# Softmax attention of two batches: where the second batch's projection stands, and in which banks

## What was changed

The projection of the second batch, the first batch's later values and its second parts become one list of 56 steps, spread over the 84 first maxima. Values and the second batch's turns use the three banks of the scores in turn; all parts, the first batch's first ones too, use the one bank of the sums. The subtraction for the low half becomes a step of its own ("low"), so that it can stand later in VectorE's list than the part in TensorE's. The counters of scores and sums start behind these 48 and 16 uses.

```diff
 def first_keys():
     for t in range(TB + 2):
         if t < TB:
             yield ("norm", 0, t)
+        g, i = divmod(t - 2, GT)
+        if g >= 1 and i == 1:
+            yield ("low", 0, g - 1, 0)
+            yield ("stack", 0, g - 1)
         if t >= 2:
             yield ("turn", 0, t - 2)
-        g, i = divmod(t - 2, GT)
         if g >= 0 and i == GT - 1:
             yield ("parts", 0, g, 0)
-            if g:
-                yield ("stack", 0, g - 1)
+    yield ("low", 0, IC - 1, 0)
     yield ("stack", 0, IC - 1)
+
+def amid_maxima():
+    for t in range(GT, TB):
+        yield ("value", 0, t)
+    for g in range(IC):
+        yield ("parts", 0, g, 1)
+    for g in range(IC):
+        for t in range(g * GT, (g + 1) * GT):
+            yield ("turn", 1, t)
+        for o in range(KD):
+            yield ("parts", 1, g, o)
+        for t in range(g * GT, (g + 1) * GT):
+            yield ("value", 1, t)
...
-def project_steps(b):
-    for g in range(IC):
-        for t in range(g * GT, (g + 1) * GT):
-            yield ("norm", b, t)
-            yield ("turn", b, t)
-        for o in range(KD):
-            yield ("parts", b, g, o)
-        for t in range(g * GT, (g + 1) * GT):
-            yield ("value", b, t)
...
 def plan():
...
-    late = iter([("value", 0, t) for t in range(GT, TB)] + [("parts", 0, g, 1) for g in range(IC)])
+    late, count = amid_maxima(), TB - GT + IC + 2 * TB + KD * IC
+    normal, owed = 0, None
     for m in range(MPU + LEAD):
         if m > MPU and m % MPU == BEHIND:
             yield ("extremes", m // MPU - 1)
         yield ("max", m)
-        if m % 4 == 3:
-            yield from itertools.islice(late, 1)
+        if owed and m > owed[0]:
+            yield owed[1]
+            owed = None
+        for what in itertools.islice(late, (m + 1) * count // (MPU + LEAD) - m * count // (MPU + LEAD)):
+            if what[0] == "parts":
+                if owed:
+                    yield owed[1]
+                owed = m + 1, ("low", *what[1:])
+            if what == ("value", 0, TB - 1):
+                yield ("norm", 1, 0)
+                normal = 1
+            yield what
+            if what[0] == "turn" and normal < TB:
+                yield ("norm", 1, normal)
+                normal += 1
+    if owed:
+        yield owed[1]
...
     for u in range(UNITS):
...
         if ic == 0:
-            if g == NG - 1:
-                yield from aside
...
-        if (g, ic) == (0, 1) and b + 1 < nb:
-            aside = project_steps(b + 1)
...
-            if jt > 0:
-                yield from itertools.islice(aside, 1)
...
 def bank(key):
-    return spare[use[key] % 4]
+    if in_sums(key):
+        return po
+    return st[use_st[key] % 3] if in_scores(key) else spare[use[key] % 4]
...
 # TensorE
 def free(key):
+    if in_sums(key):
+        if use_po[key]:
+            e.wait_ge(*ot_ok(use_po[key]))
+        return
+    if in_scores(key):
+        if use_st[key] >= 3:
+            e.wait_ge(*exp_ok(use_st[key] - 2))
+        return
     k = use[key]
     if k >= 4:
         e.wait_ge(*pm_free[k % 4](k // 4))
...
 # VectorE
-if kind == "parts":
+if kind == "low":
     b, g, o = at
     i = part_buffer(b, g, o)
     e.wait_ge(*part0(part_number(b, g, o) + 1))
-    e.tensor_tensor(PART[i][:, 1, :], bank(what), PART[i][:, 0, :].bitcast(F32),
-                    ALU.subtract).then_inc(*pm_free[use[what] % 4].up)
+    e.tensor_tensor(PART[i][:, 1, :], po, PART[i][:, 0, :].bitcast(F32),
+                    ALU.subtract).then_inc(*ot_ok.up)
```

More of the change, by code:

```diff
@@ L1981, in fourth, with halves_done, sums_read @@
                     return j >= LAST and i == HG - 1
+                IN_SCORES, IN_SUMS = 3 * TB, 2 * KD * IC
                 def score_number(j, i):
-                    return j * HG + i - max(j - LAST, 0)
+                    return IN_SCORES + j * HG + i - max(j - LAST, 0)
                 def exps_before(j):
-                    return j * HG - max(j - LAST, 0)
+                    return IN_SCORES + j * HG - max(j - LAST, 0)
+                def halves_done(n):
+                    return IN_SUMS + n
+                def sums_read(u):
+                    return IN_SUMS + u
                 def stacked(n):
@@ L2013, in plan @@
                         yield ("max", m)
-                        if m % 4 == 3:
-                            yield from itertools.islice(late, 1)
+                        if owed and m > owed[0]:
[15 more added lines that the diff above has]
+                        yield owed[1]
                     m = MPU + LEAD
-                    aside = iter(())
                     for u in range(UNITS):
@@ L2059, in plan, with in_scores, in_sums, read_up @@
                         yield ("wo", nb - 1, t)
-                use = {}
-                for what in plan():
-                    if what[0] in ("turn", "parts", "value", "extremes", "max", "tail", "ao", "wo") or (
+                def in_scores(what):
+                    return what[0] == "value" or what[0] == "turn" and what[1] == 1
+                def in_sums(what):
+                    return what[0] == "parts"
+                use, use_st, use_po = {}, {}, {}
+                for what in plan():
+                    if in_scores(what):
+                        use_st[what] = len(use_st)
+                    elif in_sums(what):
+                        use_po[what] = len(use_po)
+                    elif what[0] in ("turn", "extremes", "max", "tail", "ao", "wo") or (
                             what[0] == "score" and fourth(*what[1:])):
                         use[what] = len(use)
+                assert len(use_st) == IN_SCORES and len(use_po) == IN_SUMS
                 def bank(key):
-                    return spare[use[key] % 4]
+                    if in_sums(key):
+                        return po
+                    return st[use_st[key] % 3] if in_scores(key) else spare[use[key] % 4]
                 def read(key):
-                    return pm_free[use[key] % 4](use[key] // 4 + 1)
+                    if in_sums(key):
+                        return ot_ok(use_po[key] + 1)
+                    return exp_ok(use_st[key] + 1) if in_scores(key) else pm_free[use[key] % 4](use[key] // 4 + 1)
                 def made(key):
-                    return pm_in(use[key] + 1)
+                    if in_sums(key):
+                        return pv_ok(use_po[key] + 1)
+                    return st_ok(use_st[key] + 1) if in_scores(key) else pm_in(use[key] + 1)
+                def read_up(key):
+                    return exp_ok.up if in_scores(key) else pm_free[use[key] % 4].up
                 with nc.Block() as block:
@@ L2088, in _ @@
                             kind, *at = what
-                            if kind == "parts":
+                            if kind == "low":
                                 b, g, o = at
                                 col, i = b * L + g * GW, part_buffer(b, g, o)
-                                e.wait_ge(*read(what))
+                                e.wait_ge(*read(("parts", *at)))
                                 e.dma_start(parts[:, o * P:(o + 1) * P, col:col + GW].rearrange("s p n -> p s n"),
@@ L2103, in _ @@
                                 if n >= 2:
-                                    e.wait_ge(*st_ok((n - 1) * IC * SPU))
+                                    e.wait_ge(*st_ok(IN_SCORES + (n - 1) * IC * SPU))
                                 for dst, which in ((KS[n % 2], KEY), (QS[n % 2], QRY)):
@@ L2141, in _ @@
                                     m = e.transpose(ps[:, k * P:(k + 1) * P], XN[n % 2][:, k * P:(k + 1) * P], ident[:])
-                                m.then_inc(*pm_in.up)
+                                m.then_inc(*(st_ok if in_scores(what) else pm_in).up)
                             if kind == "parts":
@@ L2149, in _ @@
                                                  start=(k == 0), stop=(k == KD - 1))
-                                m.then_inc(*pm_in.up)
+                                m.then_inc(*pv_ok.up)
                             if kind == "value":
@@ L2156, in _ @@
                                                  wqkv1T[:, k, :], start=(k == 0), stop=(k == KD - 1))
-                                m.then_inc(*pm_in.up)
+                                m.then_inc(*st_ok.up)
                             if kind == "max":
@@ L2181, in _ @@
                                     e.wait_ge(*max_in[u % 2](3 * (u // 2) + 3))
-                                if s == 0:
+                                if j == i == 0:
                                     e.wait_ge(*ones_in(4 * NPR))
@@ L2200, in _ @@
                                     e.wait_ge(*read(("value", b, TB - 1)))
-                                    if u:
-                                        e.wait_ge(*ot_ok(u))
+                                    e.wait_ge(*ot_ok(sums_read(u)))
                                 e.wait_ge(*exp_ok(exps_before(j + 1)))
@@ L2213, in _ @@
```

(10 more changed lines are left out.)

## The computation

```python
def _L1_attn_ref(x, W_qkv, W_o):
    b, n, _ = x.shape
    qkv = (x @ W_qkv.T).reshape(b, n, H, DH).transpose(0, 2, 1, 3)
    score = jax.nn.softmax(jnp.einsum('bhif,bhjf->bhij', qkv, qkv) / SQRT_D, axis=-1)
    attn = jnp.einsum('bhij,bhjf->bihf', score, qkv)
    out = attn.reshape(b, n, F) @ W_o.T
    return out
...
x = x + _L1_attn_ref(_layernorm(x, axis=-1), L1_attn_W_qkv, L1_attn_W_o)
```

## Baseline

| what | number |
|---|---|
| median of 3 runs | 3185.69 us |
| the profiled execution's own time | 3204.12 us |
| its span | 3202.2 us |
| TensorE matmuls busy (PE) | 3038.3 us, 95% of the span |
| VectorE busy (DVE) | 2448.9 us, 76% |
| ScalarE busy (ACT) | 2059.7 us, 64% |
| granted clock, 1525 to 1540 us / 1540 to 1560 us / 1560 to 1580 us | 0.87 / 0.50 / 1.00 |
| PE and DVE busy, 1510 to 1525 us (15 us) | 13.12 us and 13.05 us |
| PE and DVE busy, 1660 to 1760 us (100 us) | 99.46 us and 85.99 us |
| PE and DVE busy, 2400 to 2600 us (200 us) | 198.66 us and 197.61 us |
| one copy of a part's high half (ACT, L2258), one subtraction for its low half (DVE, L2312) | 598 ns, 692 ns |

### Its profile

The page is one execution under the profiler, slowest core; times in us unless marked ns, Lnnn a source line. Parts: engine busy times, 40 slices in busy tenths (PEclk is TensorE's granted clock), DMA queues, the critical chain, the costliest instruction groups (busy, mean ns, idle before and its releaser), DMA issues. The chain is left out here.

```text
span 3202.2 us, 62378 instructions
## 1 busy us (share of the span) xinstructions
PE 3038.3 (95%) x24516; PEld 2015.1 (63%) x24516; DVE 2448.9 (76%) x4832; ACT 2059.7 (64%) x3769; POOL 540.1 (17%) x606
## 2 busy tenths in 40 slices
PE   7999979987999989997999999999999999998998
PEld 6899968776889978994344333334433333344998
DVE  7433467965533369995988999999999999993987
ACT  5544534444644546652578888887888888877665
POOL 3322225544322132220000000000000000000222
PEclk9999989998999999998899999999999999999999
DMA  4211120001211020002402102030303030000000
GB/s 130 83 40 40 45 75 2 2 1 54 81 52 42 27 60 1 1 1 68 67 28 45 25 13 31 5 38 2 42 2 42 2 42 2 2 2 2 14 19 23
DMA packets 60962, 100.45 MB, mean 31 GB/s; under 512 B 7632, under 2 KB 44160, under 8 KB 57984
## 3 DMA queue, kind: packets, MB, share of 16 engines
q1 hardware_dynamic: 54144, 78.62, 11.2%
q0 software_dynamic: 6528, 17.83, 1.8%
HBM read 65.36 MB, written 30.93 MB: 30 GB/s over the span
## 5 line engine op out<-in xcount | busy, mean ns | idle before, releaser
L2320 DVE TENSOR_REDUCE smxp<-psum 128x1 f32<-128x512 f32 x2048 | 1258.2, 681 | 30.1 <-PE psum L2167 28.8
L2277 ACT ACTIVATE spr<-psum 128x512 f32<-128x512 f32 x2048 | 1114.3, 596 | 218.1 <-PE psum L2191 171.7
L2167 PE MATMUL psum<-sks,sqs 48*128 48x512 f32 x2048 | 763.0, 453 | 4.8 <-DVE spart L2312 3.0
L2191 PE MATMUL psum<-sqs,sks 50*128 50x512 f32 x2048 | 753.0, 452 | 0.0
L2208 PE MATMUL psum<-spr,sv 128*32 128x256 f32 x8192 | 657.9, 392 | 11.9 <-ACT sot L2286 8.6
L2167 PEld LDWEIGHTS psum<-sks,sqs 48*128 48x128 f32 x2048 | 311.9, 186 | 417.8 <-issue 392.1
L2208 PEld LDWEIGHTS psum<-spr,sv 128*32 128x32 f32 x8192 | 163.0, 108 | 380.9 <-ACT spr L2277 292.6
L2191 PEld LDWEIGHTS psum<-sqs,sks 50*128 50x128 f32 x2048 | 302.4, 186 | 16.0 <-issue 9.3
L1849 POOL MEMSET fhqb<- 128x64 f32 x3 | 0.3, 153 | 1484.2 <-POOLq L2077 1484.2
L531 PE MATMUL psum<-w_a,hsa_hi 128*128 128x256 f32 (+1 forms) x1088 | 200.1, 282 | 1.3 <-DVE hsa_lo L781 0.7
L531 PE MATMUL psum<-w_b,hsb_hi 128*128 128x256 f32 (+1 forms) x1088 | 198.6, 281 | 1.5 <-DVE hsb_lo L781 1.4
(11 more groups left out here) (419 smaller groups left out, 5930.6 us busy)
## 6 DMA issues: line engine op xcount, KB each, us to landing
sks<-q_parts SPq DMA_DIRECT2D x42, 256.0 KB, 9.3
sqs<-q_parts SPq DMA_DIRECT2D x42, 256.0 KB, 19.9
q_parts<-spart SPq DMA_DIRECT2D x16, 512.0 KB, 2.7
f_routed_a<-yoa SPq DMA_DIRECT2D x9, 512.0 KB, 2.9
f_routed_b<-yob SPq DMA_DIRECT2D x9, 512.0 KB, 2.9
x<-in_L_attn_x_dram SPq DMA_DIRECT2D x8, 512.0 KB, 7.3
yoa<-in_L_ffn_w_dram SPq DMA_DIRECT2D x16, 256.0 KB
xga<-f_sorted_a SPq DMA_DIRECT2D x8, 512.0 KB, 3.8
```

The costliest lines, as they stand in the source:

```text
L2167: e.matmul(bank(what), QS[n % 2][rows, pr, q0:q0 + P], KS[n % 2][rows, pr, jc * GW:(jc + 1) * GW], start=True, stop=True, tile_position=(H ...
L2191: e.matmul(out, KS[n % 2][rows, pr, jt * P:(jt + 1) * P], QS[n % 2][rows, pr, ic * GW:(ic + 1) * GW], start=True, stop=True, tile_position ...
L2277: e.activation(PR[j % 2][:, HEAD[i], :], src, ACT.Exp, scale=float(DH) ** -0.5).then_inc(*done.up)
L2320: e.tensor_reduce(out[:, pr, i, jc, a:a + 1], bank(what), AX.X, ALU.max).then_inc(*pm_free[use[what] % 4].up)
```

## Expected

TensorE and VectorE were taken as nearly level in the main loop, TensorE the limit beside the second batch's projection. Loop -37, first maxima +35, half clock -6 sum to -8 us, so 3178 us, range 3160 to 3195 us.

## Timing with the edit

The edit cost 0.54% of the run time.

The changed kernel takes 3203.56 us (median of 10 runs, 3197.34 to 3211.64), the kernel before beside it 3185.54 us (10 runs, 3179.91 to 3195.56). The ratio is 1.0054, with a 95% interval of 1.0038 to 1.0070: the change costs about 18 us.

What follows compares the result with a forecast made beforehand.

Steps and rivals of the forecast that it cites:

- the loop: Main loop: the second batch's projection, with TensorE the limit beside it, moves out, giving back about 37 us.
- the first maxima: Stretch ahead of the first scores: TensorE's room doesn't hold all the moved work; 90 us, 35 us more than before.
- a stretch at half clock behind them: After the first maxima, until 1560 us: a fuller TensorE should end the half clock, saving about 6 us.
- The 12 parts: In the first maxima: 12 parts of 2.0 us sharing one bank, about 33 us.
- The wait for the bank: Parts amid the first maxima: each following part waits for ScalarE's copy and VectorE's subtraction; included in the 33 us.
- The turns: In the first maxima: 16 turns at VectorE's pace, with a normalisation beside the maxima, about 21 us.
- the strongest way to the other side: First maxima: single bank and alternating limits stretch them to some 105 us, pauses lower the clock; about 3207 us, chance 0.10.
- overlap across the phases: In the first maxima: overlap between values, turns and parts takes some off their summed times, no size given; 90 us taken.
- 28 values: In the first maxima: 28 values of about 1.1 us on TensorE, each beside one and a half maxima, some 36 us.

## Afterwards

### Why the prediction was wrong

The forecast was 3178 us, from three terms: the loop gives back 37 us, the first maxima grow by 35 us to 90 us, and a stretch at half clock behind them vanishes, 6 us. Measured were 3203.56 us, 0.54% above the kernel before.

**The main cause.** The first maxima, the stretch of 84 row maxima ahead of the first scores into which the work was moved, grew from 56.4 to 118.5 us (115.0 us in a second profile), while the loop gave back 37 us. TensorE waits seven times, 10.9 us in all, for the one bank that the parts now share, and its granted clock falls to half, in the pauses of the turns in both profiles and in those for the bank in one of the two. Both were shown by taking them away. With a second bank for the parts the stretch took 102.2 us; with useless matmuls in the pauses, and the parts still in one bank, 106.7 us at full clock although TensorE did more; with the second bank and useless matmuls ahead of the turns, 93.75 us. This last kernel took 3178.1 us, 0.9966 of the kernel before (0.9944 to 0.9989), beside 3202.81 us of the unaltered changed kernel. So about 37 us of the growth are the moved work itself, and the other 21 to 25 us are the waits and the clock.

**The loop: right.** From the first score on the kernel before needs 1397.2 us, of which about 6.6 us are the cost of half clock (15.4 us in which one group of eight matmuls of the sums follows the other after 2.16 us in place of 1.24 us). Where the clock stayed up, the changed kernel needed 1354.0 us. That is 36.6 us less at equal clock, against 37 us forecast.

**The step that failed: the parts, and the clock inside the first maxima.** The 12 parts, 2.0 us each and all in one bank, were put at about 33 us; they took 52.6 us (48.5 us in the second profile). The wait for the bank was named and priced too low, and half clock was not in the sum at all: with the second bank a part and its maxima take 2.35 us, so 12 take 28.1 us; the seven waits add 10.9 us; the remaining 13.6 us are mostly half clock, at which a part takes 3.75 us instead of 1.98 us. The turns came out at 23.5 us against about 21 us. The prediction did name this course as the strongest way to the other side, with 105 us for the stretch, a falling clock and about 3207 us, and gave a kernel slower by over 0.5% a chance of 0.10. (Its terms give 3199 us for 105 us; the rest had no price of its own. Nor did the 90 us hold anything for overlap across the phases: 36, 21 and 33 us are 90 us already.)

**The values, too small by 6 us.** 28 values were put at 36 us and took 42.4 us: a value and its share of maxima takes 1.49 us. Two maxima take TensorE 0.44 us from the start of the first to what follows, and one alone takes 0.43 us, so a list that goes two, one, two, one pays for the lone ones in full. The Trainium skill, page TensorE: Matmul & The Clock Gate, section Part 3: Packing small matmuls — row/col tiling, says that matmuls in different row groups of the array run at the same time; the trace agrees, since the second maximum of a pair, in the other 64 rows, costs 0.01 us. The stretch before was also read as 55 us, from a timeline that was cut at 1489 us; TensorE's first maximum is at 1488.21 us, which makes it 56.4 us.

**The clock: the other way inside the first maxima, and not steady behind them.** It was forecast that a fuller TensorE would lose the half clock behind the first maxima. The stretch became longer, not denser: TensorE is idle for 17 of its 118.5 us, as it was for 7 of 56.4 us before, and the granted clock is 0.81 on average, at 0.50 for 17 us on end in the first group's turns and parts, where it was 0.93 before. Behind the first score, 24 us ran at half in one execution of the changed kernel and none in another, so there the forecast gain came in one of the two. The Trainium skill, page TensorE: Matmul & The Clock Gate, section A second HAM failure mode: psum-queue depth-cycling, tells of a kernel whose TensorE idles briefly again and again as it goes round its banks, and whose clock goes down and up for it. By that rule many short pauses are enough. The trace agrees in part: the clock fell though the longest pause for the bank was 2.07 us, but in the second profile it stayed at 1.00 through the first four parts with the same three pauses.

**What was left out.** The stage ahead of the first maximum became 6 us shorter (29.5 to 23.4 us). The subtraction of a part was moved behind the next normalisations in VectorE's list, TensorE's wait for these fell from 1.30 to 0.29 us, and the clock came up earlier. With the place changed alone, in the old banks and with the subtraction in its old place, this stage took 29.5 us again; what the first parts' new bank adds to the gain was not separated.

**What stays open.** The kernel with the place alone changed took 3208.2 us, no less than the changed kernel, although in its one profiled execution the first maxima took 104.9 us and no part waited for its bank. How the clock behaved in its other runs wasn't seen. So the second bank's gain is shown in the changed kernel, and not that the old banks would have been better. Either cure alone shortened the stretch in one profile, but by whole runs neither is clear of the changed kernel: 1.0039 (1.0026 to 1.0052) with the second bank and 1.0031 (1.0013 to 1.0048) with useless matmuls in the pauses, against 1.0054 (1.0038 to 1.0070). Why the clock falls behind the first score in some executions and not in others stays open too.

### What to carry to other kernels

Work that is moved from one stage where an engine is full to another pays only if the second has idle time for it: here the loop gave back 37 us, and the first maxima, which could take little for nothing, needed 37 us more even at their best. A chain of write, copy, subtract through one bank is priced by its turnaround, not by its matmuls: two banks took 10.9 us of waits off. And short pauses on TensorE must be priced at both clocks: with two banks for the parts, a useless matmul ahead of each of 16 turns took the kernel from 1.0039 to 0.9966 of the kernel before.

### What the runs showed of the hardware

- Useless work can pay: with matmuls that nobody reads in TensorE's pauses, the stretch of first maxima went from 118.5 us at a mean clock of 0.81 (115.0 us at 0.85 in a second execution) to 106.7 us at 1.00.
- The clock can stay at half with TensorE busy without a gap: from 1588.0 to 1611.8 us of the changed kernel's profile it was 0.50, with 23.83 of 23.83 us busy, and came back at 1611.83 us with the same steps before and behind. In a second execution of the same program it stayed at 1.00 in that place.
- The turns alone, with waits of 0.8 to 1.5 us for VectorE, brought the clock from 1.00 to 0.50 in the kernel with two banks for the parts; one 128x256 matmul ahead of each turn kept it at 1.00 in all four groups.
- The same pauses don't always bring the clock down: with three waits of 1.47 to 2.07 us between the first four parts it fell during the third part in one execution of the changed kernel (3.01 us for a part of 1.98 us), and stayed at 1.00 for all four in another, with TensorE busy for 9.50 of 14.51 us.
